# Loading layer 1's weight chunks in pairs with 8 KB rows, three pairs under way, and moving the low values ahead of two folds

### What is the reference?

```python
x = x + (x @ W0.T + bias0) + scale[id0] * (x @ A0[id0].T) @ B0[id0].T
x = x + (x @ W1.T + bias1) + (x @ A1[id1].T) @ B1[id1].T
x = x + x @ W2[id2].T                      # a matrix of 4 MB for each batch
x = x + einsum('bct,bcd->bdt', x, W3[id3])  # mixes the rows
```

### What was edited?

Chunks 8 to 15 lie in memory as pairs, so that each partition's row of a pair is 8 KB, and four loads of 1 MB take the place of eight of 512 KB. The pairs at 8, 10, 12 and 14 are issued when chunks 4, 5, 6 and the pair at 8 have landed. The first three gathers of layer 2 wait for the pairs at 8, 10 and 12. On VectorE layer 1's low values come ahead of the folds of chunks 14 and 15. On GpSimd the folds of chunks 2 and 3 each come one gather earlier. The bytes loaded and the arithmetic are the same.

```diff
@@ landed
             if chunk < FIRST2:
-                return w_in[chunk], 16
+                return w_in[chunk if chunk < IN_PAIRS else chunk - chunk % 2], 16
@@ sync
+            def load_pairs(*firsts):
+                for chunk in firsts:
+                    sp.wait_ge(*landed(chunk - 6 if chunk - 6 >= IN_PAIRS else chunk // 2))
+                    sp.dma_start(raw_chunk(chunk, 2), wp[(chunk - IN_PAIRS) // 2]).then_inc(w_in[chunk], 16)
...
-            load(*range(6, 10))
+            load(6, 7)
+            load_pairs(8)
             place_biases(0)
-            load(*range(10, FIRST2))
+            load_pairs(10, 12, 14)
             place_biases(1)
@@ gpsimd
             gather_a(0, 0)
+            fold(2)
             gather_a(0, 1)
-            fold(2)
+            fold(3)
             gather_a(0, 2)
-            fold(3)
             gather_a(0, 3)
...
             for pair in range(PAIRS_AHEAD):
-                pool.wait_ge(*landed(11 + pair))
+                pool.wait_ge(*landed((8, 10, 12)[pair]))
                 load_w2(pair)
@@ vector
             weights(12)
-            fold(14, 15)
             lora_b(1)
             take_low(1)
-            weights(13, 14, 15)
+            fold(14)
+            weights(13)
+            fold(15)
+            weights(14, 15)
```

More of the change, by code:

```diff
@@ L45 @@
 CHUNKS = FIRST2 + B * KT
+IN_PAIRS = 8
 SLOT_OF_PAIR = {0: FIRST2, 1: FIRST2 + 2, 2: FIRST2 + 4, 3: FIRST2 + 6, 4: 0, 5: 2, 6: 4, 7: 6, 8: None, 9: 8, 10: 10,
@@ L92, in converted, with build @@
     return chunk + 1
-def build(nc, first, xt, wa, w2, a0, a1, b0, b1, w3, bias, mask, out):
+def build(nc, first, xt, wa, wp, w2, a0, a1, b0, b1, w3, bias, mask, out):
     ctx = ExitStack()
@@ L895 @@
     w1_columns = w1.reshape(KT, P, KT, P).transpose(0, 3, 2, 1).reshape(KT, P, FEATS)
-    wa = np.concatenate([w0_rows[1:], w1_columns])
+    wa = w0_rows[1:IN_PAIRS]
+    wp = np.ascontiguousarray(np.concatenate([w0_rows[IN_PAIRS:], w1_columns]).reshape(-1, 2, P, FEATS)
+                              .transpose(0, 2, 1, 3)).reshape(-1, P, 2 * FEATS)
     w2 = np.ascontiguousarray(np.asarray(L2_cond_weight).transpose(0, 2, 1).reshape(MATS2, PAIRS_OF, 2, P, FEATS)
@@ L908 @@
     shared = {
-        "wa": wa, "w2": w2,
+        "wa": wa, "wp": wp, "w2": w2,
         "a0": a_table(L0_cond_lora_a_weights, N_LORA[0]), "a1": a_table(L1_cond_lora_A_w, N_LORA[1]),
```

### What did one profiled run look like?

How to read it: one execution, slowest core, us unless ns; L and a number is a source line. 1 busy time by engine, 2 the same in 40 slices (tenths; PEclk the granted TensorE clock), 3 DMA queues, 4 the chain that set the end, 5 groups by cost and what they waited for, 6 DMA issues and landing times.

```text
span 101.7 us, 1415 instructions; the slowest of 8 cores (97.8 to 101.7 us)
## 1 busy us (share of the span) xinstructions
PE 91.2 (90%) x546; PEld 66.1 (65%) x546; DVE 45.4 (45%) x81; ACT 34.6 (34%) x48; POOL 34.9 (34%) x39
## 2 busy tenths in 40 slices
PE   3955879999997798999999999999999999999950
PEld 3823548887885687999999999993333333356610
DVE  5273424776779696999979401111101110110010
ACT  5022644635494399669092222002020020020010
POOL 2004899761763043303137603330332307300000
PEclk9999999999999999999999999999999999999998
DMA  2989998999997999999998899999999999999604
GB/s 33 246 219 334 222 290 161 302 330 214 281 266 198 259 290 325 300 312 354 315 338 280 300 325 335 300 322 341 306 338 325 375 371 275 357 397 327 277 2 103
DMA packets 6806, 28.60 MB, mean 281 GB/s; under 512 B 1016, under 2 KB 1392, under 8 KB 4880
## 3 DMA queue, kind: packets, MB, share of 16 engines
q0 software_dynamic: 2928, 17.89, 54.2%
q1 hardware_dynamic: 3712, 10.50, 36.2%
q10 hardware_dynamic: 160, 0.13, 0.5%
HBM read 27.45 MB, written 1.05 MB: 280 GB/s over the span
## 4 chain that ended last, share of the span: by engine, by line
PE 50%; DMA 37%; DVE 4%; issue 3%; POOLq 1%; POOL 1%; SPq 1%
DMA raw<-wa 26%; PE psum L827 16%; PE psum L785 15%; DMA raw<-w,index_sb 11%; PE psum L789 8%; PE psum L773 4%; PE psum L743 2%; PE psum L735 1%; POOLq L97 1%; DVE b_lo L582 1%; PE psum L763 1%; PE psum L801 1%; POOL raw L350 1%; PE psum L800 1%; PE psum L764 1%
## 5 line engine op out<-in xcount | busy, mean ns | idle before, releaser
L350 POOL DMA_INDIRECT raw<-w,index_sb x17 | 17.9, 1053 | 36.5 <-DMA raw<-w,index_sb 25.6
L827 PE MATMUL psum<-raw,x 128*64 128x512 f32 (+1 forms) x160 | 28.4, 509 | 0.6 <-DMA raw<-w,index_sb 0.5
L827 PEld LDWEIGHTS psum<-raw,x 128*64 128x64 f32 x160 | 11.1, 137 | 17.4 <-issue 13.7
L572 DVE TENSOR_TENSOR lower<-raw,upper 128x1024 fp32r<-128x1024 f32 x15 | 18.1, 1222 | 8.1 <-ACT upper L437 8.1
L649 DVE TENSOR_TENSOR raw<-raw,ident_plain 128x256 f32<-128x256 f32 x14 | 5.7, 424 | 29.6 <-DMA raw<-w,index_sb 29.6
L437 ACT CAST upper<-raw 128x1024 fp32r<-128x1024 f32 x15 | 15.3, 1048 | 10.0 <-POOL raw L371 4.8
L735 PE MATMUL psum<-upper,xs 128*128 128x512 f32 x56 | 14.3, 394 | 1.2 <-ACT upper L437 1.2
L735 PEld LDWEIGHTS psum<-upper,xs 128*128 128x128 f32 x56 | 10.3, 188 | 4.3 <-issue 2.3
L490 ACT COPY results<-psum 128x512 f32<-128x512 f32 (+1 forms) x4 | 2.1, 532 | 27.1 <-PE psum L827 27.1
L785 PE MATMUL psum<-x,upper 128*128 128x256 f32 x64 | 10.3, 283 | 0.0
L785 PE MATMUL psum<-x,lower 128*128 128x256 f32 x64 | 10.3, 283 | 0.0
(11 more groups left out here) (68 smaller groups left out, 81.2 us busy)
## 6 DMA issues: line engine op xcount, KB each, us to landing
raw<-wa SPq DMA_DIRECT2D x15, 512.0 KB, 5.9
raw<-xt SPq DMA_DIRECT2D x3, 256.0 KB, 7.3
out<-results SPq DMA_DIRECT2D x6, 128.0 KB, 7.3
raw<-first SPq DMA_DIRECT2D x1, 555.5 KB, 4.7
raw<-w,index_sb POOLq DMA_INDIRECT x17, 9.5
raw<-first SPq DMA_DIRECT2D x1, 256.0 KB, 6.9
a_stage<-a,index_sb POOLq DMA_INDIRECT x8
out<-results SPq DMA_DIRECT2D x2, 64.0 KB, 2.0
```

Of the source, the lines that this page charges most:

```text
L350: return nc.gpsimd.indirect_dma_start(out=to, out_offset=None, in_=table, in_offset=bass.IndirectOffsetOnAxis(ap=index_sb[0:rows_in, colum ...
L572: nc.vector.tensor_tensor(split(chunk, LO), raw_chunk(chunk), split(chunk, HI), ALU.subtract).then_inc(w_lo, 1)
L827: op = nc.tensor.matmul(y2_ps(b, n)[h * ROWS:(h + 1) * ROWS], x2[:, k, b * ROWS:(b + 1) * ROWS], raw_chunk(chunk)[:, h * BANK + cols.start ...
```

### What were the times without the change?

| | before |
|---|---|
| time, median of 3 runs (lowest to highest) | 103.75 us (103.7 to 104.33) |
| time of the profiled execution | 103.9 us |
| its span, slowest core (range over the cores) | 101.7 us (97.8 to 101.7) |
| TensorE matmul busy | 91.2 us, 90% |
| VectorE, ScalarE, GpSimd busy | 45.4, 34.6, 34.9 us |
| moved by DMA | 28.60 MB, mean 281 GB/s |
| loads of layers 0 and 1, issue to landing, median | 5.9 us |
| gathers of layer 2, issue to landing, median | 9.5 us |

### Did it help?

The kernel now needs 1.2% more time.

The changed kernel took 105.06 us in the median (104.7 to 105.98), against 104.04 us for the kernel before (some of whose runs are those of the table above). The ratio is 1.012, with a 95% interval of 1.0065 to 1.0175, so the change makes the kernel slower. Measured again in a later session the ratio was 1.0109 (1.0039 to 1.0179). The ratios compare only the faster executions of both kernels, for in some executions every kernel runs in a slower state; so they are not the quotients of the medians.

A forecast was written before the change was run, and what follows sets the result against it. Layer 0's chunk loads were taken to bound the kernel up to the first low-rank product at 33.60 us, then TensorE to 98.46; -0.6 us at the end and +0.2 at the start gave about -0.4, so 103.35 us, range 102.5 to 104.7.

The forecast's parts named there:

- no change within 1%: Whole kernel: time within 1% of the kernel before, chance 0.54; faster or slower by over 1% had 0.23 each.
- -0.6 us at the end: After the first low-rank product: shorter load stream lets TensorE give back only its late idle time, 0.57 + 0.09 us.
- +0.2 us at the start: Layer 0's loads: the pair at 8, queued behind chunk 7, takes little from it; 0.2 us of delay allowed.
- The way to a slower kernel: Early pair shares engines with chunks 6 and 7, delaying everything behind by 1 to 2 us; about 104.8 us.
- the faster rate of 8 KB rows: Load stream: 4.2 MB at 320 instead of 258 GB/s saves about 3 us, most of it off the path.
- TensorE doesn't stop in layer 1: Layer 1: its low values and the later folds have slack, so no time was put on them.

### Why was the prediction wrong?

I had predicted 103.35 us within 102.5 to 104.7, no change within 1% as the likeliest, and a sum of -0.6 us at the end and +0.2 us at the start. It took 105.06 us.

**The main cause.** The pair of chunks 8 and 9 is queued right behind chunk 7, while the small gathers of layer 0's A and B tables are under way on another queue, and GpSimd's new order issues the B gather later. Together they bring the tables to ScalarE late, B above all, and layer 0's low values wait for the cut of B. In the changed kernel the B gather was issued 1.66 us later in the mean over the cores and B was cut 1.65 us later, and the first low-rank product started 1.75 us later. On seven of the eight cores it was B's landing that ScalarE waited for last; on the eighth it was the A gathers, for 4.14 us. TensorE hardly stops after it, so this goes to the end, less 1.04 us that layers 1 and 2 gave back. Issuing the first pair at 21.6 instead of 16.8 us, with all else as in the change, moved that product from 34.00 to 31.49 us, and the ratio to the kernel before from 1.0109 to 0.9934. Putting GpSimd's order back instead gave 0.9986, and each part alone was not slower than before: 0.998 for GpSimd's order, 0.9953 for the pairs. So it takes both. How the two add up inside the queues is argued and not shown: GpSimd was done with the B gather 0.85 us later than before in one profile of the changed kernel and 0.11 us earlier in another, and B was cut late in both.

**The step that failed** is the one at the start: that chunk 7 alone sets the first low-rank product, that a pair queued behind it takes little, and 0.2 us for it. The term was +1.75 us in that profile. I had looked for who else used the DMA engines only among the large loads. On the core that I read, the chain of the profile went through chunk 7, but the lists of ScalarE and VectorE on that core show that B came last already before the change (start us, us, operation; in brackets the idle time before it and what ended it, "issue" where the profile names nothing):

```profile
27.85 1.05 ACT L449 CAST b_hi<-b_stage 64x1024 fp32r<-64x1024 f32 x1 [1.40 <-issue]
28.01 0.29 DVE L641 TENSOR_TENSOR raw<-raw,ident_plain 128x128 f32<-128x128 f32 x1 [0.30 <-DMA raw<-wa]
28.81 1.05 ACT L437 CAST upper<-raw 128x1024 fp32r<-128x1024 f32 x1
28.93 1.23 DVE L582 TENSOR_TENSOR b_lo<-b_stage,b_hi 64x1024 fp32r<-64x1024 f32 x1 [0.63 <-issue]
```

ScalarE had waited 1.40 us before it cut B; nothing but the B gather stands before that cut in the kernel, though the profile names no releaser. VectorE was through with the fold of chunk 7 at 28.30 us and then stood 0.63 us, until B's cut ended at 28.90. So B's landing had no slack, and I gave it no price. GpSimd's moved folds weren't in the sum at all.

**The way to a slower kernel** had the size about right (104.8 us) and the mechanism half right. I had feared sharing that delays chunks 6 and 7. Chunk 6 was folded earlier, 24.22 us against 24.68. Chunk 7 was folded later, 28.64 us against 27.44, but on the slowest core it had landed at 25.70 us, 2.4 us ahead of its fold, which stood in VectorE's list behind the values of A. What was delayed was on the other queue. The Trainium skill has the rule beside this, in "DMA: Bandwidth & Descriptors", section "Queues, rings and completion order": each DMA engine takes turns between the queues that have work for it, packet by packet. The trace agrees so far that work on one queue slows the other one: the B gather was cut 9.8 us after its issue in the mean, and at most 7.05 us with the pair issued 4.7 us later. The load queue had work in both cases, so turns alone don't tell them apart; what does is not shown, for no run here counts the turns.

**What held.** The stream was shortened and the late idle time of TensorE went: layer 2 took 28.60 us on all cores, 0.44 us less in the mean and 1.29 us less on the core that I had read, where I had put 0.6 us. The reason I gave, the faster rate of 8 KB rows, isn't needed for it: with rows of 4 KB issued at the same times layer 2 took 28.60 us too.

**What was wrong in my favour.** I took it from one core that TensorE doesn't stop in layer 1. On three other cores of the kernel before it did, up to 2.3 us, since the fold of chunk 15 waited 3.19 us for its load ahead of layer 1's low values. The change removed this, 0.60 us in the mean. With the pairs alone and VectorE's old order the stall was gone as well, so the earlier loads did it. The clock took some back: after a stop of 1.5 us the slowest core ran at 0.68 of full clock up to the mixing and lost 1.57 us against the others there, of which 0.86 us was left at layer 1. Another core kept its full clock after a stop of 1.48 us, so it is a risk of the stop, not its rule; the Trainium skill says in "TensorE: Matmul & The Clock Gate", Part 1, that the clock is throttled by default and that activity releases it, which fits the core that fell.

### What carries over to other kernels?

A large load issued early is not free just because it stands behind the urgent load in its own queue: list every small transfer of other queues that is under way then, and what waits for it. Where two paths meet at an engine that works in order, price both, and where the profile's chain stands still without a reason (0.63 us of "issue" here), look for the other path there. Two changes can each be free alone and cost time together: 0.998 and 0.9953 of the time before, and 1.012 with both. Where the slowest core changes from run to run, read the same moments on all cores before calling a stretch free of stalls.

### What did the runs show of the hardware?

The B gather (64 rows of 4 KB) took 9.76 us in the mean from its issue to its first use in the changed kernel measured again, against at most 7.05 us with nothing changed but the first pair issued 4.7 us later; the load queue wasn't empty in either case.

GpSimd spends 0.90 to 0.96 us on many small gathers, but one of layer 0's in each core's list takes 1.70 to 1.78 us: the B gather in the kernel before, and the fourth A gather in the changed one. In both profiles it is the second gather after the fold of chunk 3; in other runs it was the gather before that one on some cores (on three of eight with the pair issued later). So the move of a fold shifted this slow issue ahead of the B gather, and of the 1.66 us by which that gather was issued later 0.79 come from it. But the B gather itself was then quicker to issue, so GpSimd was done with it only 0.85 us later (20.37 against 19.51 us). From there to the cut it took 8.25 us, against 7.46 before. Why the one issue is slow wasn't tried.
